# Gate product of a state-space layer from high and low parts, with one conv output tile and half the state updated in place

**Trace summary.** How to read it: one execution, slowest core, us unless ns; L and a number is a source line. 1 busy time by engine, 2 the same in 40 slices (tenths; PEclk the granted TensorE clock), 3 DMA queues, 4 the chain that set the end, 5 groups by cost and what they waited for, 6 DMA issues and landing times.

```text
span 5006.3 us, 90920 instructions
## 1 busy us (share of the span) xinstructions
PE 4914.2 (98%) x26735; PEld 2765.6 (55%) x26735; DVE 3417.6 (68%) x4913; ACT 2868.2 (57%) x7476; POOL 3206.5 (64%) x2739
## 2 busy tenths in 40 slices
PE   6999999999999999999999999999999999999999
PEld 4555555555555555555555555555555555555555
DVE  3766677677667766766766676676667766766775
ACT  5556555655655565555556556555655565565554
POOL 4666666666666666666666666666666666666665
PEclk8999999999999999999999999999999999999999
DMA  2221221221112212211211121122112112111211
GB/s 100 73 72 62 73 75 61 69 72 68 66 65 76 69 65 72 72 61 69 74 67 67 68 74 65 65 73 72 62 70 77 63 69 72 68 65 66 76 68 62
DMA packets 192028, 348.26 MB, mean 70 GB/s; under 512 B 33280, under 2 KB 100352, under 8 KB 191760
## 3 DMA queue, kind: packets, MB, share of 16 engines
q1 hardware_dynamic: 192016, 348.12, 19.8%
HBM read 111.27 MB, written 33.82 MB: 29 GB/s over the span
## 4 chain that ended last, share of the span: by engine, by line
PE 86%; DVE 6%; issue 6%; ACT 0%; POOL 0%; DVEq 0%; SPq 0%; DMA 0%; POOLq 0%; ACTq 0%
PE wb L348 18%; PE wb L381 15%; PE wb L447 15%; PE py L428 14%; PE px L414 10%; PE wb L369 5%; DVE st L907 4%; PE wb L360 3%; PE py L436 2%; PE wb L400 2%; DVE wd L894 1%; DVE wd L892 1%; PE wb L392 1%; DVE lim L887 0%; DVE lim L888 0%
## 5 line engine op out<-in xcount | busy, mean ns | idle before, releaser
L907 DVE CUSTOM_DVE_ANT_0 st<-px,st,lim 128x1024 f32<-128x1024 f32 x2032 | 2636.1, 1339 | 1116.8 <-issue 927.5
L348 PE MATMUL wb<-xt,win 128*128 128x256 f32 x4192 | 997.8, 386 | 10.6 <-ACT later L574 10.5
L727 POOL TENSOR_TENSOR tap<-tap,later 128x512 f32<-128x512 f32 x786 | 965.4, 1228 | 48.3 <-ACT later L574 7.2
L428 PE MATMUL py<-st,lhc 128*32 128x512 f32 x8208 | 986.9, 598 | 1.3 <-DVE yt_lo L918 0.8
L381 PE MATMUL wb<-win,xg 128*128 128x512 f32 x2048 | 968.5, 605 | 3.1
L348 PEld LDWEIGHTS wb<-xt,win 128*128 128x128 f32 x4192 | 770.5, 191 | 148.9 <-issue 47.2
L414 PE MATMUL px<-stack,cf 32*128 32x512 f32 x4096 | 751.0, 443 | 0.0
L736 POOL TENSOR_TENSOR nmean<-sums 128x1 f32<-128x1 f32 x129 | 25.2, 196 | 1118.6 <-ACT xn L586 1118.6
L574 ACT ACTIVATE later<-wb,wc 128x256 f32<-128x256 f32 x1572 | 650.9, 510 | 0.0
L381 PEld LDWEIGHTS wb<-win,xg 128*128 128x128 f32 x2048 | 358.0, 190 | 472.7 <-issue 413.4
L414 PEld LDWEIGHTS px<-stack,cf 32*128 32x128 f32 x4096 | 303.0, 183 | 489.1 <-issue 274.9
(11 more groups left out here) (98 smaller groups left out, 5916.1 us busy)
## 6 DMA issues: line engine op xcount, KB each, us to landing
stack<-xhi SPq DMA_DIRECT2D x1032, 128.0 KB, 2.0
stack<-xn SPq DMA_DIRECT2D x516, 128.0 KB, 2.0
xt<-in_xT SPq DMA_DIRECT2D x66, 512.0 KB, 3.9
xg<-in_xT SPq DMA_DIRECT2D x129, 256.0 KB, 3.0
res<-in_xtok SPq DMA_DIRECT2D x129, 256.0 KB, 2.6
out<-res SPq DMA_DIRECT2D x129, 256.0 KB, 2.2
win<-in_w_in SPq DMA_DIRECT2D x1, 4096.0 KB, 12.2
st<-in_w_out SPq DMA_DIRECT2D x1, 2048.0 KB, 17.7
```

What stands on the lines that cost most here:

```text
L348: mm = nc.tensor.matmul(wb[bank][:, part * CH:(part + 1) * CH], win[:, kd, blk * P:(blk + 1) * P], xt[:, kd, :], start=(kd == 0), stop=(kd ...
L428: mm = nc.tensor.matmul(py[g * BSET:(g + 1) * BSET, h * HALF:(h + 1) * HALF], lhc[p][:, g, t, :], st[t % 2][:, g, h * HALF:(h + 1) * HALF] ...
L727: nc.gpsimd.tensor_tensor(acc, acc, later[q % 2][tap - 1][:, :, :, 0:n].rearrange("p k n x -> p (k n) x"), ALU.add)\
L907: nc.vector._custom_dve(ADD_SAT, out=st[t % 2][:, g, :], in0=px[i % 2][:], in1=before, s0=lim[p][:, 0, col:col + 1], s1=lim[p][:, 1, col:c ...
```

**Old kernel.**

| what | before |
|---|---|
| time, median of 3 (range) | 5007.31 us (5004.9 to 5007.68) |
| the profiled execution: its own time / its span | 5008.12 us / 5006.3 us |
| busy share PE, DVE, ACT, POOL | 98%, 68%, 57%, 64% |
| chain that ended last: PE, DVE, issue | 86%, 6%, 6% |
| of it gate product (L381), output projection (L447) | 15%, 15% |
| of it conv input (L348), contract (L428), spread (L414) | 18%, 14%, 10% |
| of it VectorE's update (L907) | 4% |
| mean granted TensorE clock | 0.994 |

**Task.**

```python
xr, gate = jnp.split(x @ W_in.T, 2, axis=-1)          # 1024 columns each
xr = xr + t_emb[:, None, :]
xc = silu(causal_depthwise_conv4(xr, W_conv) + b_conv)
xn = layernorm(xc) * ln_g + ln_b
Bm, Cm, dt = jnp.split(xn @ W_xproj.T, 3, axis=-1)    # 16 columns each
dt = jnp.tanh(dt @ W_dt.T + b_dt) * 0.01
Ad = 1.0 + dt * -jnp.tanh(A_log)
Bd = Bm * jnp.minimum(jnp.linalg.norm(xn, axis=-1, keepdims=True), 1.0)
def step(h, inputs):
    ad, bd, xt, ct = inputs
    h = jnp.clip(h * ad[:, :, None] + bd[:, :, None] * xt[:, None, :], -10.0, 10.0)
    return (h, jnp.einsum('bd,bdh->bh', ct, h))
y = scan(step, h0, ...) + D * xn
out = x + y * silu(gate) @ W_out.T
```

**Patch.** The gate's weights and its input are each split into a high part (rounded to fp32r) and a low part (the rest), and the gate product becomes three fp32r products a block instead of one f32 product. The weights are split once at the start; the input is split in every tile, high part on ScalarE, low part on VectorE. To make room, the input shares memory with `sg`, as does `x3`; the conv output has one tile instead of two; groups 2 and 3 of the state are updated in place; `oc` is dropped for half of `xn`. ScalarE copies the high part of `wd`, and the high part of `xn` is made later in ScalarE's queue. VectorE takes the reciprocal with the decays, and the limits behind the last updates. In tiles with `j` = 1, `turn_coefs` stands behind `project_out(3)`.

```diff
-        win = sb("win", [P, KD, 2 * DI])
+        win = sb("win", [P, KD, DI])
+        wg_hi = sb("wg_hi", [P, KD, DI], F32R)
+        wg_lo = sb("wg_lo", [P, KD, DI], F32R)
-        xct = [sb(f"xct{p}", [P, KI, P]) for p in range(2)]
+        xct = sb("xct", [P, KI, P])
+        xg = sg[:, HALF:DI].rearrange("p (k x) -> p k x", k=KD)
+        x3 = sg[:, 0:3 * P].rearrange("p (v x) -> p v x", v=3)
+        def state(t, g):
+            return st[:, 4 * (t % 2) + g, :] if g < 2 else st[:, g, :]
 # SyncE
+            def load_gate(T, t, c):
+                sp.wait_ge(yg_done, T + 1)
+                sp.dma_start(xg, xT[c][:, :, t * P:(t + 1) * P]).then_inc(xg_loaded, 16)
 # TensorE: gate
                 for kd in range(first, end):
-                    mm = nc.tensor.matmul(wb[bank][:], src[:, kd, :],
-                                          win[:, kd, DI + h * HALF:DI + (h + 1) * HALF], start=(kd == 0), stop=(kd == KD - 1))
+                    for a, b in ((xg_hi, wg_hi), (xg_hi, wg_lo), (xg_lo, wg_hi)):
+                        mm = nc.tensor.matmul(wb[bank][:], a[:, kd, :], b[:, kd, cols], start=(kd == 0 and a is xg_hi and b is wg_hi),
+                                              stop=(kd == KD - 1 and a is xg_lo))
 # TensorE: loop
                         project_out(2, T, j, c)
-                        turn_coefs(U, j, c)
+                        if j == 0:
+                            turn_coefs(U, j, c)
                         project_out(3, T, j, c)
+                        if j == 1:
+                            turn_coefs(U, j, c)
                         spread(T, 5, j, None)
 # ScalarE
+            def high_gate_x(T):
+                act.wait_ge(xg_loaded, 16 * (T + 1))
+                nc.scalar.activation(xg_hi[:], xg, ACT.Copy).then_inc(xg_high, 1)
+            def high_coefs(U, j, c):
+                bank, _ = bank_use(f"sm.{j}", c)
+                act.wait_ge(coef_step, 8 * U + 8)
+                wdf = wd[:].rearrange("p t n c -> p (t n) c")
+                bq = wb[bank][:, 2 * P:3 * P]
+                nc.scalar.activation(wdf[:, :, 0:2], bq.unsqueeze(2).to_broadcast([P, P, 2]), ACT.Copy).then_inc(wd_high, 1)
 # ScalarE: loop
                         normalise(U, 1 - j)
+                        if j == 1:
+                            silu_tile(1, c + 1, 1, c)
                         scale_taps(f"xrA.{j}", q, f, c)
+                        high_gate_x(T)
                         scale_last(q + 1, f)
-                        square_and_high(U, 1 - j)
+                        square(U, 1 - j)
                         tanh_dt(U, j, c)
                         expand(U)
                         scale_taps(f"xrB.{j}", q + 1, f, c)
-                        copy_out(T, j, c)
+                        copy_out(T, j, j, c)
+                        high_part(U, 1 - j)
                         silu_gate(0, T, j, c)
+                        high_coefs(U, j, c)
                         copy_coefs(U, 1 - j, j, c)
                         if j == 0:
-                            silu_tile(0, f, c)
-                            silu_tile(1, f, c)
+                            silu_tile(0, f, 0, c)
                         silu_gate(1, T, j, c)
 # GpSimd: loop
+                        convolve(f"xrA.{j}", q, f, c)
                         low_part(U, 1 - j)
-                        convolve(f"xrA.{j}", q, f, c)
 # VectorE: decays takes the reciprocal of input_coefs; update
+                if g == 2:
+                    dve.wait_ge(y_done, TS * T + t + Y0)
 # VectorE: loop
+                            if m == 3:
+                                low_gate_x(T)
...
                             if m == 6:
-                                limits_and_wd(U, 1 - j, j, c)
+                                low_coefs(U, j, c)
+                            if m == 7:
+                                limits(U, 1 - j)
```

More of the change, by code:

```diff
@@ L107, in build @@
         xt = sb("xt", [P, KD, CH])
-        xg = sb("xg", [P, KD, CH])
+        xg_hi = sb("xg_hi", [P, KD, P], F32R)
+        xg_lo = sb("xg_lo", [P, KD, P], F32R)
         tap0 = sb("tap0", [P, KI, BSET, TS * TPC])
@@ L139, in build @@
         lhc = [sb(f"lhc{p}", [P, NG, TS, BSET]) for p in range(2)]
-        st = [sb(f"st{p}", [P, NG, DI]) for p in range(2)]
-        wx3 = st[1][0:DS, 3, :]
+        st = sb("st", [P, 6, DI])
+        wx3 = dx[0][0:DS, :]
+        stage_g = st[:, 0:4, :]
         yt_hi = sb("yt_hi", [P, KI, P], F32R)
@@ L160, in build @@
         xt_loaded = sem("xt_loaded")
-        xg_loaded = [sem(f"xg_loaded{t}") for t in range(TPC)]
+        wg_loaded = sem("wg_loaded")
+        wg_parts = sem("wg_parts")
+        xg_loaded = sem("xg_loaded")
+        xg_high = sem("xg_high")
+        xg_low = sem("xg_low")
         bank_ready = [sem(f"bank_ready{p}") for p in range(2)]
@@ L194, in build @@
         coef_step = sem("coef_step")
+        wd_high = sem("wd_high")
         coef_done = sem("coef_done")
@@ L242, in _ @@
                 sp.dma_start(dst[:], src).then_inc(loaded, 16)
-            sp.dma_start(win[:], w_in).then_inc(win_loaded, 16)
+            sp.dma_start(win[:], w_in[:, :, 0:DI]).then_inc(win_loaded, 16)
             def load_chunk(f, c):
@@ L302, in _ @@
             load_chunk(0, None)
-            load_gate(0, 0, None)
-            for dst, src in ((st[0][:].rearrange("p a b -> p (a b)").rearrange("p (k x) -> p k x", k=KI), w_out),
+            for dst, src in ((st[:, 0:4, :].rearrange("p a b -> p (a b)").rearrange("p (k x) -> p k x", k=KI), w_out),
                              (grow, g_rows), (brow, b_rows), (drow, d_rows)):
                 sp.dma_start(dst[:], src).then_inc(late_loaded, 16)
+            sp.wait_ge(setup_raw, 2)
+            sp.dma_start(stage_g, w_in[:, :, DI:2 * DI]).then_inc(wg_loaded, 16)
             sp.wait_ge(*read_out("first3", None))
@@ L320, in _ @@
                     load_residual(2 * c)
-                    load_gate(1, c, c - 1)
+                    load_gate(2 * c, 0, c)
                     stack_first(2 * c + 1, 1)
@@ L326, in _ @@
                     load_residual(2 * c + 1)
-                    load_gate(0, c + 1, c)
+                    load_gate(2 * c + 1, 1, c)
                     stack_first(2 * c + 2, 0)
@@ L359, in turn_xc @@
                 for b in range(4):
-                    mm = nc.tensor.transpose(ps[:, b * P:(b + 1) * P], xct[p][:, 4 * h + b, :], idn[:])
+                    mm = nc.tensor.transpose(ps[:, b * P:(b + 1) * P], xct[:, 4 * h + b, :], idn[:])
                 mm.then_inc(bank_ready[bank], 1)
@@ L372, in project_bcd, with gate @@
                     mm.then_inc(bank_ready[bank], 1)
-            def gate(h, first, end, j, c):
+            def gate(h, first, end, T, j, c):
                 if first == 0:
                     pe.wait_ge(*vacant(f"ga{h}.{j}", c))
-                    pe.wait_ge(xg_loaded[j], 16 * (c + 1))
+                    pe.wait_ge(xg_low, T + 1)
                 bank, _ = bank_use(f"ga{h}.{j}", c)
-                src = xg[:, :, j * P:(j + 1) * P]
+                cols = slice(h * HALF, (h + 1) * HALF)
                 for kd in range(first, end):
-                    mm = nc.tensor.matmul(wb[bank][:], src[:, kd, :],
-                                          win[:, kd, DI + h * HALF:DI + (h + 1) * HALF], start=(kd == 0), stop=(kd == KD - 1))
+                    for a, b in ((xg_hi, wg_hi), (xg_hi, wg_lo), (xg_lo, wg_hi)):
+                        mm = nc.tensor.matmul(wb[bank][:], a[:, kd, :], b[:, kd, cols], start=(kd == 0 and a is xg_hi and b is wg_hi),
+                                              stop=(kd == KD - 1 and a is xg_lo))
                 if end == KD:
@@ L428, in contract @@
                         mm = nc.tensor.matmul(py[g * BSET:(g + 1) * BSET, h * HALF:(h + 1) * HALF], lhc[p][:, g, t, :],
-                                              st[t % 2][:, g, h * HALF:(h + 1) * HALF],
+                                              state(t, g)[:, h * HALF:(h + 1) * HALF],
                                               start=(t == 0), stop=(t == TS - 1), tile_position=(0, g * BSET))
@@ L460, in _ @@
             for blk in range(KI):
-                nc.tensor.matmul(px[1][:, 0:NPROJ], st[1][:, 0, 0:P], wxg[:, blk, 0:NPROJ], start=(blk == 0), stop=(blk == KI - 1))
+                nc.tensor.matmul(px[1][:, 0:NPROJ], st[:, 4, 0:P], wxg[:, blk, 0:NPROJ], start=(blk == 0), stop=(blk == KI - 1))
             for blk in range(KI):
-                mm = nc.tensor.matmul(px[1][:, HALF:HALF + NPROJ], st[1][:, 1, blk * P:(blk + 1) * P],
-                                      st[1][:, 2, blk * NPROJ:(blk + 1) * NPROJ], start=(blk == 0), stop=(blk == KI - 1))
+                mm = nc.tensor.matmul(px[1][:, HALF:HALF + NPROJ], st[:, 5, blk * P:(blk + 1) * P],
+                                      dx[1][:, blk * NPROJ:(blk + 1) * NPROJ], start=(blk == 0), stop=(blk == KI - 1))
             mm.then_inc(setup_t, 1)
@@ L486, in _ @@
```

(94 more changed lines are left out.)

17 lines of the change are left out of this document (2 added, 15 removed).

**Effect.** The kernel now needs 2.3% less time.

| what | before | after |
|---|---|---|
| time, median | 5006.33 us | 4890.56 us (4888.84 to 4890.94) |
| ratio, 95% interval | | 0.9768 (0.9751 to 0.9785) |
| the profiled execution's span | 5006.3 us | 4888.5 us |
| mean granted TensorE clock | 0.994 | 0.994 |

The kernel is 116 us faster. The median before is that of four runs, one more than in the table ahead of the change. First the page after: its first two lines, then the costliest groups that bear on the change. Columns of a group are line, engine, operation, operands, count, then busy us and mean ns of one, then idle us before it and what ended it.

What follows compares the result with a forecast made beforehand. TensorE, busy 98%, bounds the tile, with VectorE's updates as a floor. From 5007 us, 102 us saved (64 x 1.25 + 64 x 0.35) and 10 us added at the start give 4915 us, between 4865 and 4955.

Steps and rivals of the forecast that it cites:

- The product's price: Gate product: a half takes 3.63 us in f32, twelve fp32r products 2.95; TensorE's work shrinks about 1.4 us a tile.
- a part of TensorE's saving is cut off by VectorE: Spread 6 to 7: VectorE's updates already set this interval, so the quarter of the gate in it saves nothing.
- the floor: VectorE's two updates need 3.57 us from spread to spread; spread 7 to 0 falls to that, saving 0.55 us.
- The j = 1 tiles: Late coefficient transposes delay updates 10 and 11: spread 6 follows spread 5 after 4.6 us, saving only about 0.35 us.
- The start: Ahead of the loop: splitting the gate's weights adds about 10 us, net of a smaller first load.
- What was held to be hidden: High part on ScalarE, low part on VectorE in an idle stretch, later high part of xn: no time added.
- The way to the other side: Late high part delays transfers past spread 0, or banks free late: 0.4 us a tile, 5060 us; chance slower 0.05.

**Why the time fell by 116 us, and where the prediction was right and wrong.**

Some words first. A tile is 128 tokens, and a pass of the loop has two, j = 0 and j = 1. A spread is a group of four matmuls that gives VectorE the input of its next two updates; a tile has eight, 0 to 7, and the time is the sum of the distances from spread to spread. `wd` holds coefficients that VectorE and ScalarE make and TensorE transposes behind spread 7. The limits are two VectorE instructions on 16 elements a partition, with a copy of 4 elements behind them.

**The cause.** The main cause is the gate product: with it alone put back to f32 the kernel took 4980.5 us, so 90 of the 116 us hang on it. The other 26 us are what the rest of the change gives on balance, mainly since TensorE no longer waits for wd: in that run the interval from spread 7 to the next spread 0 is 3.83 us, against 4.11 in the kernel before.

The rest of the change is a gain only as a whole. With the limits and the high part of wd put back on VectorE, ahead of the low part, the kernel took 5000.9 us, 110 more; with this and the f32 product it took 5133.7 us, 243 more and 127 us slower than the kernel before. So what is left then (GpSimd's low part of xn behind the convolution's first half, the later high part, the late transposes, the longer start) loses by itself, and 117 of the 127 us stand in the one interval from spread 7 to the next spread 0 (5.18 and 4.88 us instead of 4.12 and 4.11). It moves the three adds of GpSimd's convolution onto the moment at which VectorE used to compute the limits: with j = 0 they start 5.33 us behind spread 5 instead of 2.95. A limit, or the copy behind the limits, both from SBUF to SBUF, that starts while an add is running lasts until the add ends: 0.76 us and 1.0 us instead of 0.17 us for 16 elements. Placing the limits behind the last updates takes them out of TensorE's way; with the limits alone put back in front the kernel took 4941.2 us, 51 us more.

**The product's price was right.** Forecast: a half of the gate in f32 takes 3.63 us and twelve fp32r products 2.95. In the changed kernel the interval from spread 5 to 6 with j = 0, which holds one half, fell from 4.39 to 3.75 us, 0.64 where 0.7 was said; over 64 tiles that is 4 us.

**That a part of TensorE's saving is cut off by VectorE was right.** The forecast held that no interval from spread to spread can be shorter than two updates with their hand-overs, so that 1.4 us less work a tile would not give 1.4 us. Shown by leaving out one of the three products of each block, a further 1.87 us of products a tile: with j = 0 only the one interval above the floor shrank, from 3.75 to 3.51 us, and the kernel became slower, not faster (4934.5 us), as TensorE's granted clock fell behind a longer wait.

**The floor was mis-sized: this step failed.** The prediction read the 3.57 us between spreads 6 and 7 as VectorE's floor, since the updates ended 0.11 us ahead of the spread. It was TensorE's own work: with the f32 product put back alone the interval returned to 3.57 us, and with the fp32r one it is 3.51 us in all tiles, with the spread 0.06 us behind the updates. So the quarter of the gate in this interval, said to save nothing, saved 0.065 us, and the interval behind spread 7 fell by 0.605 us, to 3.51, instead of by 0.55 (the forecast's own 4.15 less 3.57 would have been 0.58). Both together are about 0.12 us a tile, 15 us over 128 tiles.

**The j = 1 tiles lost less than forecast.** The forecast had the late transposes push spread 6 to 4.6 us behind spread 5; measured 4.47. VectorE's decays and reciprocal take 1.65 us, as said, but start 0.11 us behind spread 5 instead of 0.3. 64 x 0.13 = 8 us. The mechanism is shown: with the coefficients' transposes at their old place in these tiles too, the interval was 3.75 us and the kernel took 4872.7 us, 18 us less than the changed one; part of the gain went into the interval in front of it, which grew by 0.46 us, as the transposes there wait for ScalarE to leave the PSUM bank.

**The start.** Forecast 10 us, an estimate that no row carried; measured 5.2 us (first spread at 105.07 us instead of 99.86). The floor's 15 us, the j = 1 tiles' 8 and the start's 5, less the 4 us by which the product saved less than said, make the 24 us between 4915 and 4890.6.

**What was held to be hidden was hidden, but the limits' part in it went unseen.** The new low part of the gate's input takes VectorE 1.6 us (j = 0) and 2.6 us (60 of the 64 tiles with j = 1); it ends 0.55 us behind the end of a GpSimd multiply and fits in front of a longer wait: the interval from spread 3 to 4 is 4.31 us as before. The limits' new place got no price in the forecast at all, as the first limit took 0.175 us in the median before (0.80 at most). It kept the other moves from costing 51 us.

**The way to the other side** (a late high part that delays the stacking transfers past spread 0) did not happen: the interval in front of spread 0 is 3.51 us in both kinds of tile, set by the updates alone.

The Trainium skill's page "SBUF — State Buffer", section "Who interferes with whom", says that VectorE and GpSimd share a pair of ports, that a `tensor_scalar` or copy within SBUF can take it, and that whoever comes second is blocked for the whole instruction. The traces agree: the limit, and in another run a 4-element copy (1.25 us instead of 0.16), ended 0.03 to 0.04 us behind the end of GpSimd's add.

**What to carry to other kernels.**

When two engines pass work back and forth, measure the distance between hand-overs in each interval and ask for each whose time it is; an interval where both finish within 0.1 us belongs to neither until one of them is changed. A matmul made cheaper pays only where TensorE's own work is the longer one, and making it shorter still can cost time through the clock, 44 us here. Small VectorE instructions that read and write SBUF should not stand between a result and its reader while GpSimd streams: move them to where nobody waits, and check this again whenever GpSimd's order is changed.

**What was not expected of the hardware.**

- With one of the three gate products left out, TensorE waited 1.67 us ahead of spread 6 with j = 1, in a loop in which its waits ahead of other spreads are 0.8 us at most. In the tile looked at, a granted clock of 0.61 to 0.63 followed in the next 4.5 us (so for the most part at the lower level, 1.2 of 2.4 GHz), and the matmuls behind the spread took 3.57 us instead of 1.92. The interval was 1.3 us longer in 45 of 64 tiles; in 19 the same wait cost nothing. In the changed kernel, where the wait at this place is 0.74 us, the clock stayed at 0.994 on average.
- A VectorE instruction on 4 or 16 elements a partition took 0.75 to 1.25 us, up to eight times its own time, when it met an add of GpSimd; one that read PSUM took its usual 0.41 us beside the add.
- Two parts of the change that cost 90 and 110 us when put back alone cost 243 us together, since the longer gate product moved VectorE's small instructions against GpSimd's adds.
